# Cross-attention and feed-forward layer on one core: the prologue issued in another order, with weight loads behind the head stacks

**Profiler page.** The page is one execution under the profiler, slowest core; times in us unless marked ns, Lnnn a source line. Parts: engine busy times, 40 slices in busy tenths (PEclk is TensorE's granted clock), DMA queues, the critical chain, the costliest instruction groups (busy, mean ns, idle before and its releaser), DMA issues.

```text
span 748.6 us, 16443 instructions
## 1 busy us (share of the span) xinstructions
PE 731.0 (98%) x6106; PEld 350.6 (47%) x6106; DVE 467.4 (62%) x936; ACT 597.8 (80%) x679; POOL 16.9 (2%) x21
## 2 busy tenths in 40 slices
PE   9998999999999999999999999999999999999996
PEld 6532343374334733356333653337433473333485
DVE  4551486467854687447775478646785468655876
ACT  3597798968998599985999679896899869999963
POOL 0000000000000000000000000000000000000000
PEclk9999999999999999999999999999999999999998
DMA  8995498335981378623894238923597037871001
GB/s 270 162 222 132 108 206 156 95 57 148 183 176 33 51 189 184 131 56 82 167 188 124 48 123 172 153 92 56 140 199 165 1 55 185 173 178 57 1 1 60
DMA packets 42195, 93.23 MB, mean 125 GB/s; under 512 B 10928, under 2 KB 23728, under 8 KB 38832
## 3 DMA queue, kind: packets, MB, share of 16 engines
q1 hardware_dynamic: 42032, 92.52, 56.6%
q10 hardware_dynamic: 128, 0.26, 0.3%
HBM read 38.21 MB, written 4.19 MB: 57 GB/s over the span
## 4 chain that ended last, share of the span: by engine, by line
issue 95%; PE 3%; DVE 1%; POOL 0%; POOLq 0%
PE slot L405 1%; PE bank L427 1%; PE slot L427 1%; POOL rstd L289 0%; DVE ctx_s L947 0%; DVE ctx_s L1099 0%; DVE ctx_s L1110 0%; POOLq L291 0%; PE bank L358 0%; POOLq L289 0%; DVE flag L1297 0%; POOL minus_half L284 0%; DVE small L1295 0%; POOLq L1391 0%
## 5 line engine op out<-in xcount | busy, mean ns | idle before, releaser
L791 ACT ACTIVATE probs<-slot 128x1024 f32<-128x1024 f32 x512 | 483.3, 1030 | 48.1 <-PE slot L381 45.5
L392 PE MATMUL bank<-probs,v_aug 128*32 128x512 f32 x2048 | 255.1, 598 | 0.1
L381 PE MATMUL slot<-q_stack,k_stack 64*128 64x512 f32 x1024 | 178.9, 438 | 6.9 <-ACT probs L791 5.1
L381 PEld LDWEIGHTS slot<-q_stack,k_stack 64*128 64x128 f32 x1024 | 82.8, 184 | 161.4 <-ACT probs L791 131.5
L392 PEld LDWEIGHTS bank<-probs,v_aug 128*32 128x32 f32 x2048 | 55.6, 109 | 96.9 <-issue 73.5
L405 PE MATMUL slot<-x_parts,w_sign 128*128 128x512 f32 x256 | 72.1, 414 | 0.0
L341 PE MATMUL bank<-wv,ctx_s 128*32 128x256 f32 x1024 | 67.6, 383 | 0.0
L802 ACT ACTIVATE hf<-slot,b_s,alpha 128x512 f32<-128x512 f32 x48 | 36.6, 776 | 30.7 <-DVE h_parts L1083 28.3
L405 PEld LDWEIGHTS slot<-x_parts,w_sign 128*128 128x128 f32 x256 | 45.8, 188 | 14.6 <-issue 7.4
L416 PEld LDWEIGHTS slot<-w_sign,h_parts 128*128 128x128 f32 x384 | 50.1, 188 | 4.9 <-DVE h_parts L1083 2.2
L416 PE MATMUL slot<-w_sign,h_parts 128*128 128x256 f32 x384 | 52.0, 283 | 0.0
(11 more groups left out here) (130 smaller groups left out, 592.4 us busy)
## 6 DMA issues: line engine op xcount, KB each, us to landing
k_stack<-k_split SPq DMA_DIRECT2D x200, 128.0 KB, 4.7
q_stack<-q_split SPq DMA_DIRECT2D x252, 64.0 KB, 2.8
stage<-in_mask SPq DMA_DIRECT2D x16, 512.0 KB, 4.6
xnT<-in_mask SPq DMA_DIRECT2D x16, 512.0 KB, 5.7
ctx_s<-in_ctx_t SPq DMA_DIRECT2D x7, 1024.0 KB, 5.1
k_stack<-k_split SPq DMA_DIRECT2D x112, 64.0 KB, 2.3
xn<-in_x SPq DMA_DIRECT2D x9, 512.0 KB, 3.6
y<-in_x SPq DMA_DIRECT2D x7, 512.0 KB, 4.7
```

What stands on the lines that cost most here:

```text
L381: done = nc.tensor.matmul(slot_of(e, last)[:, a * S:(a + 1) * S], k_stack[ROWS * a:ROWS * (a + 1), p, kc * P:(kc + 1) * P], q_stack[ROWS * ...
L392: last = nc.tensor.matmul(bank[g % 2][32 * h:32 * h + 32, :], v_aug[:, kc, g % 2, (g // 2) * GH + h, :], probs[:, e % 8, (h % 2) * S:(h % ...
L791: nc.scalar.activation(probs[:, e % 8, :], slot_of(e, last)[:], ACT.Exp, scale=SCALE).then_inc(exp_done, 1)
```

**Timings so far.**

| what | value |
|---|---|
| median of 3 runs | 748.53 us |
| the profiled execution | 750.35 us, span 748.6 us |
| PE busy | 731.0 us (98%) |
| ACT busy | 597.8 us (80%) |
| DVE busy | 467.4 us (62%) |
| granted TensorE clock, mean | 0.995 |
| issue share of the chain that ended last | 95% |

**Task.**

```python
# per batch b of 8: x (512,256), ctx (1024,256), mask all zero; 16 heads of 16; FFN 256 -> 1024 -> 256
q = layernorm(x) @ Wq.T + bq;  k = ctx @ Wk.T + bk;  v = ctx @ Wv.T + bv        # split in heads
attn = softmax(q @ k.T / 4 + mask) @ v
x = x + attn @ Wo.T + bo
# binarised weights: bw = mean(|w|, axis=1, keepdims=True) * sign(w)
x = x + gelu(layernorm(x) @ bw1.T + b1) @ bw2.T + b2
```

**Modification.** The computation is the same. In the prologue x is loaded first, and wk, bk, wq and bq are issued by ScalarE's DMA queue. Q is projected before the second half of K; the first group's K stack is gathered in two halves (eight DMAs for the first 512 keys on `stack_ready[0]`, eight for the rest on `rest_ready`, four of those issued by ScalarE). VectorE forms the sums of |w2| (ScalarE's two Abs are gone), and three V pieces, not two, are projected before the first step. On SyncE the w2 loads, w1 loads and the stacks come in another order: w2 is loaded a second time for its signs behind stack(1), both w1_t halves and the FFN constants move behind stack(3), and so does the next batch's context. On VectorE the signs of w2 are taken in the first batch where those of w1 were, norm_x(1) moves behind take_even(0), and the signs of w1 move ahead of k_low(1, 0).

```diff
+            load_x(0, xn, x0_loaded)
             sp.dma_start(ctx_s[:, :, 0:S], ...).then_inc(ctx0_loaded[0], 16)
...
+            sp.wait_ge(k_lo, 2)
+            stack_k(0, slice(0, S))
+            sp.wait_ge(q_hi, 2)
+            stack_q(0, range(2))
             sp.wait_ge(k_lo, 4)
-            stack_k(0)
+            for r in range(2):
+                for odd in range(2):
+                    sp.dma_start(k_stack[..., 0:2, S:T], k_split[..., S:T]).then_inc(rest_ready, 16)
             sp.wait_ge(q_lo, 2)
-            stack_q(0, range(2))
+            stack(1)
+            sp.wait_ge(w1_used, 1)
+            for half in range(2):
+                sp.dma_start(w2t_raw[half], w2_t[:, half * T:(half + 1) * T]).then_inc(w2t_loaded, 16)
             load_x(1, xn, x_loaded)
-            stack(1)
-            sp.wait_ge(alpha_ready, 2)
+            stack(2)
+            stack(3)
             for half in range(2):
                 sp.dma_start(w1t_raw[half], w1_t[:, half, :]).then_inc(w1t_loaded, 16)
+            sp.wait_ge(v_ready, NV)
+            load_ctx(1)
             sp.dma_start(b1_s[:], b1).then_inc(ffn_loaded, 16)
             sp.dma_start(wo[:], wo_t).then_inc(ffn_loaded, 16)
             sp.dma_start(bo_s[:], bo_row).then_inc(ffn_loaded, 16)
             sp.dma_start(b2_s[:], b2_row).then_inc(ffn_loaded, 16)
-            stack(2)
-            sp.wait_ge(v_ready, NV)
-            load_ctx(1)
-            stack(3)
# TensorE, prologue
+            project_v(0, bank[1])
...
             project_q(1, ...)
+            pe.wait_ge(ctx0_loaded[1], 16)
+            project_k(2, half_slot(0, 0))
+            project_k(3, half_slot(0, 1))
+            project_v(2, half_slot(2, 1))
+            pe.wait_ge(abs_ready, 2)
+            mean_w2(half_slot(2, 0))
...
# ScalarE, prologue
+            act.dma_start(wk[:], wk_t) ... bk, wq, bq
             k_high(0, 0), k_high(0, 1), q_high(0, 0), q_high(0, 1)
             act.wait_ge(q_lo, 2)     # four q_stack DMAs
+            k_high(0, 2, half_slot(0, 0))
+            k_high(0, 3, half_slot(0, 1))
+            act.wait_ge(k_lo, 4)
+            four k_stack DMAs for [S:T] on rest_ready
# VectorE, first batch
-                if first:
-                    norm_x(1, 2)
                 take_v(n, 4, bank[1], p)
                 if first:
-                    signs of w1
+                    sign_w2()
                 take_even(n, 0)
                 weigh_even(n, 0)
+                if first:
+                    norm_x(1, 2)
...
                 if first:
+                    sign_w1()
+                    dve.wait_ge(ffn_loaded, 64)
                     k_low(n + 1, 0, bank[0])
```

More of the change, by code:

```diff
@@ L81, in layer @@
         stage = sb("stage", [P, T])
-        w2t_raw = probs[:, 4:6, :]
+        w2_raw = probs[:, 4:6, :]
         w1t_raw = [t[:].rearrange("p m c -> p (m c)") for t in (y, xn2)]
+        abs_sum = xn2[:, 0:2, :]
+        w2t_raw = [t[:].rearrange("p c n -> p (c n)") for t in (hf, attnT)]
         mask_parts = [stage[:], xnT[:].rearrange("p c n -> p (c n)")] * 2
@@ L114, in layer @@
         wq_loaded, wv_loaded, ctx0_loaded = sem("wq_loaded"), sem("wv_loaded"), [sem("ctx0_loaded0"), sem("ctx0_loaded1")]
-        const_loaded, w1_loaded, w1t_loaded, w2_loaded, ffn_loaded = sem("const_loaded"), sem("w1_loaded"), sem("w1t_loaded"), sem("w2_loaded"), sem("ffn_loaded")
+        bk_loaded, bq_loaded, halves_loaded, rest_ready = sem("bk_loaded"), sem("bq_loaded"), sem("halves_loaded"), sem("rest_ready")
+        w1_loaded, w1t_loaded, w2_loaded, w2t_loaded, ffn_loaded = sem("w1_loaded"), sem("w1t_loaded"), sem("w2_loaded"), sem("w2t_loaded"), sem("ffn_loaded")
         x_loaded, ctx_loaded, res_loaded = sem("x_loaded"), sem("ctx_loaded"), sem("res_loaded")
@@ L118, in layer @@
         stack_ready = [sem(f"stack_ready{g}") for g in range(NG)]
-        mean_w_set, exponent_set, abs_ready, w2_used = sem("mean_w_set"), sem("exponent_set"), sem("abs_ready"), sem("w2_used")
+        mean_w_set, exponent_set, w2_used, w1_used = sem("mean_w_set"), sem("exponent_set"), sem("w2_used"), sem("w1_used")
+        zero_set, abs_ready = sem("zero_set"), sem("abs_ready")
         alpha_ready, alpha_taken, signs_ready = sem("alpha_ready"), sem("alpha_taken"), sem("signs_ready")
@@ L175, in stack @@
                 stack_q(g)
+            load_x(0, xn, x0_loaded)
             sp.dma_start(ctx_s[:, :, 0:S], ctx_t[0].rearrange("(t p) n -> p t n", p=P)[:, :, 0:S]).then_inc(ctx0_loaded[0], 16)
-            sp.dma_start(wk[:], wk_t).then_inc(wk_loaded, 16)
-            load_x(0, xn, x0_loaded)
+            sp.dma_start(ident[:], ident_in).then_inc(ident_loaded, 16)
+            sp.dma_start(wv[:], wv_t).then_inc(wv_loaded, 16)
             sp.dma_start(ctx_s[:, :, S:T], ctx_t[0].rearrange("(t p) n -> p t n", p=P)[:, :, S:T]).then_inc(ctx0_loaded[1], 16)
-            sp.dma_start(bk_s[:], bk).then_inc(const_loaded, 16)
@@ L182, in _ @@
[L182 to L186, removed]
             sp.dma_start(bv_s[:], bv_row).then_inc(wv_loaded, 16)
-            sp.wait_ge(ctx0_loaded[1], 16)
-            sp.dma_start(w2t_raw, w2_t.rearrange("p (a n) -> p a n", a=2)).then_inc(w2_loaded, 16)
+            for half in range(2):
+                sp.dma_start(w2_raw[:, half, :], w2_t[:, half * T:(half + 1) * T]).then_inc(w2_loaded, 16)
@@ L190, in _ @@
             for m, to in enumerate((hf, attnT)):
                 sp.dma_start(to[:].rearrange("p c n -> p (c n)"), w1[:, m * T:(m + 1) * T]).then_inc(w1_loaded, 16)
+            sp.dma_start(halves[:], halves_in).then_inc(halves_loaded, 16)
+            sp.wait_ge(k_lo, 2)
+            stack_k(0, slice(0, S))
+            sp.wait_ge(q_hi, 2)
+            stack_q(0, range(2))
             sp.wait_ge(k_lo, 4)
-            stack_k(0)
+            for r in range(2):
+                for odd in range(2):
+                    sp.dma_start(k_stack[ROWS * odd + DH * r:ROWS * odd + DH * (r + 1), 0:2, S:T].bitcast(F32),
+                                 k_split[DH * odd:DH * (odd + 1), r % 2, :, S:T]).then_inc(rest_ready, 16)
@@ L359, in transpose_y, with mean_w2 @@
                 last.then_inc(ty_ready, 1)
[L361 to L364, removed]
+            def mean_w2(to):
+                for half in range(2):
+                    last = nc.tensor.matmul(to[:, 0:D], mean_w[:], abs_sum[:, half, :],
+                                            start=(half == 0), stop=(half == 1))
                 last.then_inc(alpha_ready, 1)
@@ L373, in scores @@
                         pe.wait_ge(stack_ready[g], stacked(g, n))
+                    if e == KC and isinstance(n, int) and n == 0:
+                        pe.wait_ge(rest_ready, 128)
                     if e == TURN and not last:
@@ L436, in iteration @@
                 scores(n, 0, 3, last)
-                if first:
-                    pe.wait_ge(v_taken, NV * n + 2)
-                    project_v(2, bank[0])
-                else:
+                if not first:
                     project_v(2, bank[0], 1)
-                if not first:
                     values(p, 30)
@@ L639, in _ @@
             project_k(1, half_slot(0, 1))
-            pe.wait_ge(ctx0_loaded[1], 16)
-            project_k(2, half_slot(1, 0))
-            project_k(3, half_slot(1, 1))
+            pe.wait_ge(wv_loaded, 32)
+            project_v(0, bank[1])
             pe.wait_ge(ident_loaded, 16)
@@ L646, in _ @@
                 transpose_x(c, half_slot(2, c))
-            pe.wait_ge(wv_loaded, 32)
-            project_v(0, bank[1])
             project_v(1, bank[0])
@@ L651, in _ @@
             pe.wait_ge(tx_taken, 2)
-            project_q(0, half_slot(2, 0))
-            project_q(1, half_slot(2, 1))
-            pe.wait_ge(abs_ready, 1)
-            pe.wait_ge(k_lo, 4)
[L656 to L660, removed]
+            project_q(0, half_slot(1, 0))
+            project_q(1, half_slot(1, 1))
+            pe.wait_ge(ctx0_loaded[1], 16)
+            pe.wait_ge(k_lo, 2)
+            project_k(2, half_slot(0, 0))
[3 more added lines that the diff above has]
+            mean_w2(half_slot(2, 0))
+            pe.wait_ge(q_lo, 2)
+            for m in range(6):
+                nc.tensor.matmul(half_slot(1, 0)[:, 0:P], mean_w[:], mean_w[:], start=True, stop=True)
+            pe.wait_ge(k_lo, 4)
+            pe.wait_ge(alpha_taken, 1)
+            pe.wait_ge(v_taken, 3)
             iteration(0, None, True, False)
@@ L786, in stacks_built @@
                     act.wait_ge(stack_ready[g], stacked(g, b))
+                if isinstance(b, int) and b == 0:
+                    act.wait_ge(rest_ready, 128)
             def exps(n, first, end, last):
@@ L862, in iteration @@
                     exps(n, 44, 64, last)
-            act.wait_ge(const_loaded, 48)
+            act.dma_start(wk[:], wk_t).then_inc(wk_loaded, 16)
+            act.dma_start(bk_s[:], bk).then_inc(bk_loaded, 16)
+            act.dma_start(wq[:], wq_t).then_inc(wq_loaded, 16)
```

(69 more changed lines are left out.)

**Forecast.** It took loads, conversions and stack gathers to bound the prologue, then TensorE and ScalarE; the late context's 11.5 us shift, swallowing the front's 2 us, less 1.50 given back, nets about 10 us: 758.5 us, range 753.5 to 762.5.

**Outcome.** Change in run time: +2.0%.

The kernel after takes 763.51 us (median of four, 763.39 to 763.62) against 748.43 us before: ratio 1.0201, 95% interval 1.0185 to 1.0217. It is slower, as forecast, but by 15.1 us and not 10; the range ended at 762.5 us.

A forecast was written before the change was run, and what follows sets the result against it.

The forecast's parts named there:

- The context load, forecast at 64 us and landing at 71: First batch, SyncE's queue: next context issued at 64 us, where it was 52.35, landing about 71 us; shift 11.5 us.
- no slack: First batch: TensorE wanted the context at 59.41 us, just as it landed, so any later landing makes it wait.
- The stacks: SyncE's queue in the first batch: each group's stack costs 5.56 + 5.10 = 10.7 us of issues, three ahead of the context.
- The forecast that x and Q first would bring the first exponential to about 27.2 us: Prologue: x lands about 2.5 us sooner, Q precedes half of K; first exponential 27.2 us against 29.16, a gain of 2.
- the sum for the context: SyncE's queue: 27 + 3 x 10.7 + about 3 = 62 us, or 65 with slower issues; taken as 64 us.
- A lower clock could add 1 us or so: TensorE after the idle stretch of the first batch: a lower clock could add 1 us or so.
- Given back: 1.50 us for the last stack: First batch: ScalarE's 1.50 us wait for the last stack goes, as that stack is now complete in time.

**Why the direction was right and the size was not.**

**Main cause.** TensorE waits for the next batch's context in the middle of the first batch, because SyncE issues that load late. SyncE issues one DMA after another, and the change put the load 14.1 us later, from 52.35 to 66.49 us. Of these, 29.71 - 25.62 = 4.1 us are the later start, behind the prologue, of stack(1), the first of the three stacks that SyncE gathers during the batch. The other 10 us are the new order: the last stack (11.1 us of issues), two loads of w2 and one of x now stand ahead of the context, and the four loads of FFN constants behind it. TensorE stood idle 7.0 us until it came and then projected K at half the clock (3.62 us, not 1.92). With that one load moved behind the last stack in the otherwise unchanged kernel, 748.3 us became 757.3 us: 9.0 of the 15.1 us. With the old order of loads under the new prologue (x's norm and K's last low part early) the kernel took 756.8 us beside 750.1, 6.7 us slower than before. The two parts give 15.7 us where 15.1 were measured. That they match so closely is partly luck: the interval of the second (ratio 1.0068 to 1.0135) spans 5 to 10 us, and of the 7.6 us by which its K projection started later, TensorE came 3.95 us late by itself, behind a first exponential at 32.96 us, and waited only 3.66 us for the context.

**The context load, forecast at 64 us and landing at 71: right mechanism, 3 us short.** It was issued at 66.49 us and there at 73.9, 7.4 us later. That there was no slack was right: before the change it landed at 52.35 + 6.6 = 58.95 us and was used at 59.41. The stacks too were priced rightly (10.4 to 11.7 us a group). What was off is where they start.

**The forecast that x and Q first would bring the first exponential to about 27.2 us, a gain of 2 us, and stack(1) to about 27 us: this step failed.** The exponential came at 30.84 us, 1.7 us later than before, and stack(1) at 29.71 us, not 27. The start of stack(1) was a term of the sum for the context, and its 2.7 us are most of the 3 that were missing there: from it to the context's issue passed 36.8 us, as 27 to 64 had allowed. x was indeed there sooner (5.54 against 7.67 us). But with x first, half of the context landed behind TensorE's warm-up, and K began at 7.56 us, not 6.35. The last K now waits for ScalarE's own DMA issues (2.60 us) and stands behind a sum of w2. That sum reads w2 with a stride and takes 1.88 us, where the sum of w1 over as many elements in a row, with 4 sums per partition to write and not 256, takes 1.21 us. In the timeline of the kernel after:

```profile
20.29 2.60 ACTq L890 DMA_DIRECT2D q_stack<-q_split  x4
...
22.94 1.26 ACT L790 ACTIVATE k_split<-slot,bk_s 128x512 fp32r<-128x512 f32 x2 [3.46 <-PE slot L327]
...
24.33 1.88 DVE L1138 TENSOR_REDUCE xn<-probs 128x256 f32<-128x1024 f32 x1
26.24 0.75 DVE L996 SCALAR_TENSOR_TENSOR k_split<-slot,bk_s,k_split 128x512 fp32r<-128x512 f32 x1
...
28.71 1.21 DVE L1144 TENSOR_REDUCE alpha<-hf 128x4 f32<-128x1024 f32 x1
```

The profile names TensorE as what the high part at 22.94 us waited for, but TensorE began that projection at 18.59 us and was through its first half by about 20.4; what held the high part was ScalarE's queue, which issued DMAs until 20.29 + 2.60 = 22.89 us. With K's low part moved ahead of that sum, stack(1) started 1.9 us sooner and the kernel took 762.2 us, although the first exponential came later, at 31.47 us. As long as TensorE waits for the context, the prologue's end that counts is thus the one that SyncE waits for, not the first exponential, and the forecast named the wrong one as the gain.

**"A lower clock could add 1 us or so": real, 1.7 us, and left out of the sum.** The projection that follows the wait took 3.62 us where it took 1.92 us before; the granted clock in that stretch of the kernel after (columns: window, its length, busy time of each engine, PEclk, DMA share, GB/s) was:

```profile
57.00:63.00 6.00, 4.00 (x18) 1.75 (x18) 2.07 (x5) 0.61 (x2) 0.53 (x1) 0.50 0.95 158
74.00:77.50 3.50, 3.50 (x20) 1.01 (x24) 1.34 (x4) 0.00 (x0) 0.00 (x0) 0.51 0.67 235
```

0.51 is the level of 1.2 GHz, after 7 us without a matmul; 0.50 stood in the stretch behind the wait for the norm as well. The Trainium skill, "TensorE: Matmul & The Clock Gate", section "HAM oscillation — how this bites in real kernels", says that a wait for a DMA between matmuls lets the clock gate close, so that the next work starts at the lower rate. These rows agree.

**"Given back: 1.50 us for the last stack": about right, as an estimate.** In the profiled execution of the kernel before, ScalarE waited 1.50 us for the last stack, TensorE then 2.15 us for ScalarE, and a Q projection behind that took 3.08 us where the next took 1.90:

```profile
67.75 0.50 PE L381 MATMUL slot<-q_stack,k_stack 64*128 64x512 f32 x2 [2.15 <-ACT probs L791]
...
69.58 3.08 PE L311 MATMUL bank<-xnT,wq 128*32 128x512 f32 x16
```

From the start of the K projection to that of the second Q projection it took 75.22 - 59.41 = 15.8 us; the kernel after took 88.20 - 73.99 = 14.2 us, although its K projection was 1.7 us slower. So 3.3 us came back between these two. That execution of before was 1.9 us over its median. If the excess lies in this stretch, which no profile of an execution near the median shows, 1.4 us come back in the medians. The whole is then 14.6 us for the later start of the K projection, plus 1.7 for the clock, less 1.4: 14.9 us, where 15.1 were measured. The forecast had 11.5 (71 - 59.4 is 11.6) less 1.5, and so was 3 us short in the start and had the clock's share beside the sum, not in it.

**What the forecast did not see and the measured time hides.** The norm of the next x came 5.9 us later for TensorE (59.00 against 53.09 us), with 4.1 us of waiting. Put back, it changed nothing (763.55 us), since the wait for the context grew from 7.0 to 11.5 us. And behind the context stood the signs of w1: with the context alone moved ahead, TensorE waited 5.92 us for VectorE, which had waited 10.13 us for w1, and the kernel still took 761.3 us. With w1 ahead of the last stack as well, it took 758.3 us: TensorE waited for neither, and still came to the K projection 9.9 us later than before the change, by a first exponential 3.5 us later, 4.4 us of waiting for the norm and the halved clock behind that. With the norm and K's low part early too it was 755.4 us, 6.6 us over the kernel before. Each cure laid the next wait open, and the first exponential and the norm, which cost nothing while the context came last, then counted.

**Open.** How the prologue's 6.7 us split into its parts was not tried one by one. Only the place of the sum of w2 was (stack(1) 1.9 us sooner), worth 1.3 us in the median. What ScalarE's DMA issues and x's place at the head of the loads cost is read from rows, not from a run.

**What to carry to other kernels.**

When one engine issues dozens of DMAs in a row, treat its stream as a timetable: write down when each load is issued, when it lands and when it is first used, and look for the load with no slack (here 0.46 us). A load put behind a group of gathers is late by their issue time, 10 to 12 us here, however small it is. And before a prologue is counted as shorter, ask which of its ends starts that stream: while the last arrival is a load of that queue, a first exponential that moves is worth nothing if the queue's start doesn't. And once that load is early, look again, as the next wait is then the one that counts.

**What the runs showed of the hardware.**

A gather's issue cost SyncE much the same whatever it moved. In the kernel after, eight gathers of Q (64 KB each) cost it 5.11 us, 0.64 us each, and eight of K (128 KB each) 5.20 to 5.32 us, with one set at 6.45; the gathers of Q from 60 us on landed 2.6 us after issue. The 48 gathers of three groups filled 5.32 + 5.11 + 6.45 + 5.22 + 5.20 + 5.90 = 33.2 us of its queue. The Trainium skill, "DMA: Bandwidth & Descriptors", section "Issuing engines are not separate DMA queues", says that DMAs issued from any engine run on the same 16 DMA engines, and calls the time of an initiation usually small beside the DMA. For one DMA the rows agree (0.64 us of 2.6). For 48 in a row, whose moves overlap and whose issues don't, the issues add up, and the measurement stands. The DMA engines were busy too, 0.81 to 1.08 by the profile's share in these stretches, so that the issues would be as long with idle DMA engines is not shown.

The same 1 MB context load took from 5.0 to 10.8 us from issue to landing: 5.0 in the kernel before with that load moved behind the last stack, 6.6 before the change, 7.4 after it, 10.0 in the old order under the new prologue, and 10.8 with w1_t just ahead of it and the last stack's gathers just behind. In the old order the stretch was shared with the gathers of stack(3), as it was before the change, where it took 6.6; why it differs is open. The DMA view of that run's window from 50 to 62 us (issues, KB each, us to landing):

```profile
k_stack<-k_split SPq DMA_DIRECT2D x9, 128.0 KB, 7.9
ctx_s<-in_ctx_t SPq DMA_DIRECT2D x1, 1024.0 KB, 10.0
```

A short wait in the prologue had two outcomes. Where TensorE had waited 1.0 to 1.8 us for the first half of the context, the K projection took 3.67 us; in the two profiled executions where it had waited 2.04 and 2.11 us it took 5.37 us at a partly halved clock (0.69 over 7.5 to 13 us). The waits were longer there because the warm-up matmuls had ended sooner (they took 4.4 and 4.5 us, not 4.9 to 5.5); K began at the same time. In one of the two, stack(1) started 1.8 us later (31.49 against 29.71 us) with the same prologue. Before the change there was no wait at this place. It may be one source of the spread of 2.7 us in both kernels; that is not shown, and the kernel before spreads by as much without it.
